# Non-local attention and whitening: a new table of steps for three engines, and two jobs given to the DMA queues

## What was changed

The functions of ScalarE, VectorE and GpSimd are called at other steps. In VectorE's loop the maximum now stands ahead of the residual of the same step. ScalarE makes one copy of the high part of phi in place of three, and a DMA from SBUF to SBUF makes the second. The running sum of y is an accumulating DMA issued by GpSimd. sigma is multiplied into w_out once.

```diff
-    MOMENT_STEPS = (13, 29, 45, 57)
+    MOMENT_STEPS = (13, 29, 45, 61)
+    XHI_STEPS = (4, 10, 14, 20, 26, 30, 34, 42)
+    PHI_STEPS = (6, 12, 16, 22, 24, 34, 36, 40)
...
+                dve.tensor_scalar(w_o[:, :], w_o[:, :], sig[:, 0:1], None, ALU.mult).then_inc(s_wscaled, 1)
...
+            project_at = {step: k for step, kind, k in items if kind == "project"}
+            def projected(q, steps, later=0):
+                image, step = divmod(q - later, STEPS)
+                if step not in steps:
+                    return None
+                return project_at.get(image * STEPS + PROJ_STEPS[steps.index(step)])
...
+                    def second_phi(k):
+                        buf, place = which(k)
+                        cols = slice(place * P, (place + 1) * P)
+                        sp.wait_ge(s_phihi, k + 1)
+                        sp.dma_start(phi[DA:2 * DA, buf, cols].bitcast(F32),
+                                     phi[0:DA, buf, cols].bitcast(F32)).then_inc(s_phi2[buf], 16)
...
                     if opening:
                         for k in range(4, TILES + 2):
                             load_xt(k)
+                        for k in range(TILES):
+                            second_phi(k)
+                        sp.wait_ge(s_phi2[0], 16 * TILES)
...
-                        _n, kind, k = at_step.get(q - 4, (None, None, None))
-                        if kind == "project" and k + 4 < loads:
+                        k = projected(q, XHI_STEPS, 2)
+                        if k is not None and k + 4 < loads:
                             load_xt(k + 4)
+                        k = projected(q, PHI_STEPS, 1)
+                        if k is not None:
+                            second_phi(k)
...
-                        act.copy(phi_hi[SHIFT:, k % 2, :], phi_pool[SHIFT:, k % 2, :]).then_inc(s_phihi, 1)
-                        act.wait_ge(s_phihi, k + 1)
-                        for m in range(2):
-                            act.copy(phi[m * DA:(m + 1) * DA, buf, cols],
-                                     phi_hi[SHIFT:, k % 2, :].bitcast(F32)).then_inc(s_phi, 1)
+                        act.copy(phi[0:DA, buf, cols], phi_pool[:, k % 2, :]).then_inc(s_phihi, 1)
...
                         # ScalarE's loop, after split_o and exponentiate
-                        for before in (1, 2, 3):
-                            _n, kind, k = at_step.get(q - before, (None, None, None))
-                            if kind == "chunk" and before == 1:
-                                exp_sum(k)
-                            elif kind == "turn_g" and before == 1:
-                                copy_g(k)
-                            elif kind == "project" and before == 1:
-                                theta_hi(k)
-                            elif kind == "project" and before == 2 and k + 2 < loads:
-                                split_x(k + 2)
-                            elif kind == "project" and before == 3:
-                                stack_phi(k)
+                        _n, kind, k = at_step.get(q - 1, (None, None, None))
+                        if kind == "chunk":
+                            exp_sum(k)
+                        elif kind == "turn_g":
+                            copy_g(k)
+                        elif kind == "project":
+                            theta_hi(k)
+                        k = projected(q, PHI_STEPS)
+                        if k is not None:
+                            phi_hi(k)
+                        k = projected(q, XHI_STEPS)
+                        if k is not None and k + 2 < loads:
+                            split_x(k + 2)
...
-                        dve.wait_ge(s_recip, t + 1)
-                        dve.tensor_scalar(scale[:, t % 2, :], recip[:, t % 2, :], sig[:, 0:1], None,
-                                          ALU.mult).then_inc(s_scale, 1)
...
                         # VectorE's loop
                         t, b = divmod(q, MB)
+                        _n, kind, k = at_step.get(q - 1, (None, None, None))
+                        if kind == "chunk":
+                            maximum(k)
                         if b in (3, 5) and t >= 1:
                             residual(t - 1, b // 5)
-                        if b == 5 and t >= 1:
+                        if b == 7 and t >= 1:
                             split_y(t - 1)
                         if b == 2:
                             weight_scale(t)
                         if b == 0 and t >= 1:
                             split_o(t - 1)
-                        for before in (1, 2, 4):
-                            _n, kind, k = at_step.get(q - before, (None, None, None))
-                            if kind == "chunk" and before == 1:
-                                maximum(k)
...
                         # GpSimd: sum_y, and its loop
-                        pool.tensor_tensor(y_sum[:, :, :], y_sum[:, :, :], y_val[:, t % 3, :, :],
-                                           ALU.add).then_inc(s_ysum, 1)
+                        pool.dma_start(y_sum[:, :, :], y_val[:, t % 3, :, :], accum_op=ALU.add).then_inc(s_ysum, 16)
...
-                        if b == 5 and t >= 1:
-                            split_y(t - 1)
-                        if b == 1 and t >= 2:
-                            sum_y(t - 2)
                         if q + SPLIT_AHEAD < last_q and is_split(q + SPLIT_AHEAD):
                             split_e(q + SPLIT_AHEAD)
-                        _n, kind, k = at_step.get(q - 3, (None, None, None))
-                        if kind == "project" and k + 2 < loads:
+                        if b == 6 and t >= 1:
+                            sum_y(t - 1)
+                        if b == 0 and t >= 2:
+                            split_y(t - 2)
+                        k = projected(q, XHI_STEPS, 1)
+                        if k is not None and k + 2 < loads:
                             split_x(k + 2)
-                    sum_y(tiles - 2)
+                    split_y(tiles - 2)
                     sum_y(tiles - 1)
+                    pool.wait_ge(s_ysum, 16 * tiles)
```

More of the change, by code:

```diff
@@ L107, in attention_whitening_kernel @@
         phi = sb("phi", [P, 2, M], F32R)
-        phi_pool = sb("phi_pool", [P, 2, P])
-        phi_hi = sb("phi_hi", [P, 2, P], F32R)
+        phi_pool = sb("phi_pool", [DA, 2, P])
         g_pool = sb("g_pool", [P, MB, P])
@@ L115, in attention_whitening_kernel @@
         total = sb("total", [P, TURNS, NC])
-        scale = sb("scale", [P, 2, NC])
         recip = sb("recip", [P, 2, NC])
@@ L133, in attention_whitening_kernel @@
         s_const0 = sem("s_const0")
+        s_ysum = sem("s_ysum")
+        s_wscaled = sem("s_wscaled")
         s_const = sem("s_const")
@@ L161, in attention_whitening_kernel @@
         s_phihi = isem("s_phihi")
-        s_phi = isem("s_phi")
+        s_phi2 = [isem("s_phi2_0"), isem("s_phi2_1")]
         s_philo = isem("s_philo")
@@ L176, in attention_whitening_kernel @@
         s_recip = isem("s_recip")
-        s_scale = isem("s_scale")
         s_y = isem("s_y")
@@ L180, in attention_whitening_kernel @@
         s_ylo = isem("s_ylo")
-        s_ysum = isem("s_ysum")
         s_mom = isem("s_mom")
@@ L227, in _ @@
                 dve.wait_ge(s_setup_dma, 16 * SETUP_LOADS)
+                dve.tensor_scalar(w_o[:, :], w_o[:, :], sig[:, 0:1], None, ALU.mult).then_inc(s_wscaled, 1)
+                dve.wait_ge(s_wscaled, 1)
                 tp = [(w_t[:, :, :], slice(k * DA, (k + 1) * DA)) for k in range(3)]
@@ L390, in _ @@
                         sp.wait_ge(s_row[k], 16 * NC * len(range(2 + k, rows, 2)))
+                        sp.wait_ge(s_phi2[k], 16 * TILES * len(range(2 - k, GROUP, 2)))
                 @block.tensor
@@ L446, in scores @@
                             done = TILES * (1 if opening else image)
-                            pe.wait_ge(s_phi, 2 * done)
+                            pe.wait_ge(s_phi2[image % 2], 16 * TILES * (1 if opening else (image + 1) // 2))
                             pe.wait_ge(s_philo, done)
@@ L563, in theta_hi, with phi_hi @@
                                  half_of("project", k)[0:SHIFT, 0:NT]).then_inc(s_th_hi, 1)
-                    def stack_phi(k):
+                    def phi_hi(k):
                         buf, place = which(k)
@@ L569, in stack_phi @@
                         act.wait_ge(s_phipool, k + 1)
-                        if k >= 2:
-                            act.wait_ge(s_philo, k - 1)
-                        act.copy(phi_hi[SHIFT:, k % 2, :], phi_pool[SHIFT:, k % 2, :]).then_inc(s_phihi, 1)
-                        act.wait_ge(s_phihi, k + 1)
-                        for m in range(2):
-                            act.copy(phi[m * DA:(m + 1) * DA, buf, cols],
-                                     phi_hi[SHIFT:, k % 2, :].bitcast(F32)).then_inc(s_phi, 1)
+                        act.copy(phi[0:DA, buf, cols], phi_pool[:, k % 2, :]).then_inc(s_phihi, 1)
```

(48 more changed lines are left out.)

## The program it belongs to

```python
# x: (16, 64, 64, 256) f32; per image N = 4096 pixels, M = 1024 pooled ones
theta = x @ w_theta                       # N x 32
phi = maxpool2x2(x @ w_phi)               # M x 32
g = maxpool2x2(x @ w_g)                   # M x 128
attn = softmax(theta @ phi.T, axis=-1)    # N x M
y = sigma * (attn @ g) @ w_out + x        # N x 256

f = y.T - mean                            # over all 16 * 4096 pixels, 256 channels
ff = (1 - EPS) * f @ f.T / (n - 1) + EPS * eye(256)
out = (inv(cholesky(ff)) @ f).T * gamma + beta
```

## The kernel as it stood

| what | us |
|---|---|
| median of 3 runs (2710.75 to 2711.45) | 2711.21 |
| the profiled execution's own time | 2711.1 |
| its span | 2709.4 |
| TensorE matmul busy (PE) | 2553.2 (94%) |
| VectorE busy (DVE) | 1920.3 (71%) |
| ScalarE busy (ACT) | 1756.6 (65%) |
| GpSimd busy (POOL) | 1471.1 (54%) |
| of it the running sum of y, `y_sum<-y_sum,y_val`, 128 instructions | 308.0 |

### Profiler output for the unedited kernel

One profiled execution on the slowest core, in us unless ns is written; L12 is line 12 of the kernel. 1 busy time (PEld: TensorE's weight loads), 2 busy tenths in 40 slices (PEclk: granted clock), 3 DMA queues, 4 the chain that ended last, 5 costly groups with the idle time before them and its releaser, 6 DMA issues. The chain is left out here.

```text
span 2709.4 us, 35436 instructions
## 1 busy us (share of the span) xinstructions
PE 2553.2 (94%) x10883; PEld 1837.4 (68%) x10883; DVE 1920.3 (71%) x2505; ACT 1756.6 (65%) x3091; POOL 1471.1 (54%) x1032
## 2 busy tenths in 40 slices
PE   5999999999999999999999999999999995899998
PEld 3666666666666666666666666666666663688887
DVE  7677777777777777777777777777777653566665
ACT  5667676767666676767667677676767660355555
POOL 3566666666666666666666666666656661111111
PEclk8999999999999999999999999999999996899999
DMA  2323233332323232323232323232322223699995
GB/s 83 109 86 96 91 94 94 90 98 75 110 73 103 84 102 86 102 86 102 86 102 86 102 79 108 79 97 83 101 78 79 78 71 140 220 358 355 356 356 216
DMA packets 167875, 338.18 MB, mean 125 GB/s; under 512 B 85280, under 2 KB 85664, under 8 KB 167712
## 3 DMA queue, kind: packets, MB, share of 16 engines
q1 hardware_dynamic: 149280, 269.09, 32.0%
q0 software_dynamic: 18432, 67.12, 6.1%
HBM read 201.66 MB, written 134.22 MB: 124 GB/s over the span
## 5 line engine op out<-in xcount | busy, mean ns | idle before, releaser
L588 ACT ACTIVATE dump<-ps_scores,neg_max 128x1024 bf16<-128x1024 f32 x512 | 570.2, 1114 | 402.0 <-DVE neg_max L689 399.3
L511 PE MATMUL ps_oy<-e_val,g_val 128*128 128x512 f32 x1536 | 786.1, 593 | 0.0
L596 ACT ACTIVATE e_val<-ps_st 128x512 f32<-128x512 f32 x1024 | 589.5, 597 | 261.3 <-PE ps_st L488 257.2
L689 DVE TENSOR_REDUCE neg_max<-ps_scores 128x1 fp32r<-128x1024 f32 x512 | 623.8, 1219 | 64.7 <-PE ps_scores L451 61.8
L451 PE MATMUL ps_scores<-phi,theta 96*128 96x512 f32 x1024 | 526.9, 596 | 6.2 <-ACT dump L588 6.2
L488 PE MATMUL ps_st<-theta,phi 97*128 97x512 f32 x1024 | 450.2, 440 | 52.8 <-ACT e_val L596 48.8
L796 POOL TENSOR_TENSOR x_lo<-x_raw,x_hi 128x1024 fp32r<-128x1024 f32 x126 | 300.2, 2383 | 318.0 <-ACT x_hi L557 318.0
L819 POOL TENSOR_TENSOR y_split<-y_val,y_split 128x1024 fp32r<-128x1024 f32 x127 | 304.3, 2396 | 224.1 <-DVE y_split L738 224.1
L451 PEld LDWEIGHTS ps_scores<-phi,theta 96*128 96x128 f32 x1024 | 195.7, 192 | 253.4 <-issue 234.6
L806 POOL TENSOR_TENSOR e_lo<-e_val,e_hi 128x512 fp32r<-128x512 f32 x256 | 341.4, 1333 | 20.5
L488 PEld LDWEIGHTS ps_st<-theta,phi 97*128 97x128 f32 x1024 | 192.5, 188 | 180.1 <-ACT e_val L596 116.8
(11 more groups left out here) (174 smaller groups left out, 4671.5 us busy)
## 6 DMA issues: line engine op xcount, KB each, us to landing
x_raw<-in_xT SPq DMA_DIRECT2D x128, 512.0 KB, 3.6
x_nat<-in_xN SPq DMA_DIRECT2D x128, 512.0 KB, 5.6
y_spill<-y_val SPq DMA_DIRECT2D x127, 512.0 KB, 2.9
theta<-y_spill SPq DMA_DIRECT2D x64, 512.0 KB, 6.3
y_split<-y_spill SPq DMA_DIRECT2D x64, 512.0 KB, 6.4
out<-y_val POOLq DMA_DIRECT2D x64, 512.0 KB, 6.1
out<-x_nat POOLq DMA_DIRECT2D x64, 512.0 KB, 6.1
theta<-neg_max SPq DMA_DIRECT2D x512, 0.5 KB, 3.2
```

The lines of the kernel that those rows point to most:

```text
L511: pe.matmul(acc, g_val[:, u, b, :], e_val[:, q % RING, :], start=first, stop=last).then_inc(s_av, 1)
L588: act.activation(dump[:, k % 2, :], half_of("chunk", k), ACT.Exp, bias=neg_max[:, t % TURNS, j:j + 1].bitcast(F32), accum_out=total[:, t % ...
L596: act.activation(e_val[:, q % RING, :], ps_st[:, q % 2, :], ACT.Exp).then_inc(s_e, 1)
L689: dve.tensor_reduce(neg_max[:, t % TURNS, j:j + 1], half_of("chunk", k), AX.X, ALU.max, negate=True).then_inc(s_max, 1)
```

## A guess before measuring

The prediction took TensorE as the bound (770.5 of 800 us busy). Stalls of 96 us less 65 us won back gave +31, plus 0 to 5 us; it put the sum at +29: 2740 us, range 2697 to 2772.

## On the chip

Change in run time: +6.9%.

The changed kernel takes 2897.68 us, median of 4 runs (2892.16 to 2903.97), against 2711.2 us: the ratio is 1.069, 95% interval 1.066 to 1.072. It is 186 us slower. The profiled execution has a span of 2902.3 us.

A forecast was written before the change was run, and what follows sets the result against it.

The forecast's parts named there:

- its waits, 78 us before: TensorE's waits in the image loop: 48.8 us for exponentials, 16.6 for a bank, 12.9 for the residual; the gain's ceiling.
- the new tables 65 of them: Image loop: moved cast and phi copies, fewer copies and sigma multiplies, and GpSimd relief win back about 65 of 78 us.
- the step that turns this around: Step b = 3: maximum ahead of first residual half stalls TensorE's second project_out half 1.2 us, 80 times, 96 us.
- the danger that the accumulating transfers delay the rows: A further danger: accumulating transfers delay the max rows that the transposed scores need; no size or chance given.
- the opening and the last transfer: The opening's phi transfers and the last accumulating transfer, hidden by nothing, add an estimated 0 to 5 us.

## Looking back

### Why the prediction was wrong

The prediction was 2740 us, slower by 29, with an upper bound of 2772. The kernel took 2898 us.

**What was right.** The kernel is bound by TensorE, and only its waits, 78 us before, could be won. The forecast gave the new tables 65 of them. With the maximum and the residual put back in their old order and the running sum back on GpSimd, the rest of the change took 2642.2 us, 69 us less than before, and the waits that had been 78 us were 19. The forecast also named the step that turns this around: VectorE takes the maximum ahead of the residual, and TensorE waits for the residual. It priced that at 80 stalls of 1.2 us, 96 us. With the accumulating transfer moved four steps away, the changed kernel took 2740.0 us and showed 80 such waits, 76 us in all.

**The main cause.** It is that order of VectorE's, and it costs far more than its stalls. Undoing it alone in the changed kernel gave 2664.5 us, 233 us less. Only 60 us of these are waits for the residual. The rest are two costs that it sets off:

- *The row maxima come late, 94 us.* Four transfers of 0.5 KB in each tile carry them to TensorE's operand `theta`. The residual's second half also runs behind a maximum now. By the timeline (all pairs of 300 us) a residual half ends 3.4 us after its product in the median; before, it was 1.4 us, and with only the order undone 1.0 us. The store of y waits for it, and SyncE works in order: store, load of x, four row transfers. SyncE waited for the maximum itself 60 times with the order undone and never in the changed kernel, where the store held it. In the median of the same 300 us the rows start 4.4 us after the product, and with the order undone 3.2 us. They fall in the middle of the traffic, and TensorE waits 112 us for them where it waits 18 us with the order undone.
- *The clock falls, 73 us.* I call clock loss one minus the granted clock, times the length, added up over the loop. The short stalls of up to 1.2 us did not lower TensorE's clock: with 80 of them and nothing else the clock loss was 4 us, as before. A wait of 2.66 us for rows was followed by 4 us at a granted 0.58, and 78 us were lost in all, against 5 us with the order undone. Without the accumulating transfer (2792.0 us) a wait of 2.34 us, and one like it in each image, still cost 44 us of clock over the loop.

**The step that failed.** The forecast took the order's cost as stalls times their length and took the 65 us off, as if waits add; it named the danger that the accumulating transfers delay the rows, but gave it no price and no place in the range, and it had no term for the clock. It looked at the first residual half alone and did not follow the second to the store and on to the rows.

Measured in pieces, taking 2642.2 us (sum on GpSimd, old order) as the base: the transfer at b = 6 alone +22, the new order alone +150, both together +256. So 84 us come only where the two meet, and the order by itself already costs 150 us in place of 96. Of these 97 are waits and 40 are clock; the clock falls behind one stall of about 2.5 us in each image. In the kernel with the transfer at b = 2 order and transfer together were +98, of which 76 are the stalls and 22 stand in no wait that I found. In the kernel before, the same transfer at b = 6 cost 40 us.

That the forecast's 2740 us is also what this last kernel of the new tables took, 2740.0, is partly luck: the stalls were 76 us and not 96. Nor do the forecast's own terms give its 29 us: 96 less 65 is 31, and with 0 to 5 us for the opening and the last transfer it is 31 to 36.

**Where the transfers meet.** The sum's transfer does not slow the other large ones (3.0 and 4.9 us to landing, 2.9 and 5.4 before), but a row of 0.5 KB takes 6.8 us to land where it took 3.1. The Trainium skill's page "DMA: Bandwidth & Descriptors", section "Queues, rings and completion order", says that each DMA engine takes turns between the queues it has work for, a packet at a time; by that rule a small transfer waits for its turn behind large packets even on another queue. The trace fits this: with the sum on GpSimd a row lands in 4.0 us, and with the sum's transfer at b = 2 also in 4.0 us. No run shows the turns themselves.

Late rows and slow rows are each cheap, and dear together. With the sum on GpSimd and the new order the rows start as late (4.4 us after the product), but four take 2.7 us to issue and one lands in 4.0: TensorE waits 1.2 us in all. With the transfer and the old order they take 4.2 us to issue and 6.2 to land, but they start at 3.2: 18 us. With both they start at 4.4, take 4.5 to issue and 6.8 to land: 112 us. And the queue's own order counts as well: with a load of x put behind the rows, and a copy of phi behind the store, their waits fell from 112 to 53 us and the time by 102 us. That these share the cause is shown; how much of a row's 6.8 us is its turn at the engines was not measured.

### What to carry to other kernels

When a call is moved ahead of another on one engine, follow both results to their last user, through stores and through whatever stands behind the store in an in-order queue; price the late user's traffic too, and not only the first wait. Small transfers that TensorE needs should be issued ahead of large ones and away from them in time: moving the 512 KB transfer of each tile by four steps was worth 158 us here, with the same bytes. And a wait that is cheap at 1.2 us can be dear at 2.4: treat stalls that may meet as one, and look at the granted clock before adding up waits.

### What the runs showed that was not expected

- The clock: 80 waits of up to 1.2 us in the loop left it at 1.00, and so did every one of the 88 waits of 1.2 to 1.7 us in the loops of the eight kernels, the opening left out. Of 87 waits from 1.7 us up, 66 were followed by a lower clock (0.50 to 0.72 in the next 5 us) and 21 were not. The shortest that was followed by a drop had 1.73 us; the longest that was not had 3.07 us, in the kernel before with the accumulating transfer. So the length of a wait does not decide alone, and what else does, no run shows. The loss over the loop was 78 us with 46 such waits, 44 with 15, 30 with 18 and 5 with 8.
- The accumulating transfer of 512 KB landed in 8.5 us among the other transfers, in 5.1 us at the same step of the kernel before and in 4.5 us at the quieter step, while plain loads of the same size hardly changed.
- The subtraction for g's low part on VectorE took 3.17 us beside GpSimd's work in the kernel with the sum on GpSimd, and 1.60 us in the changed kernel. In the stall at 1057.5 us the maximum and the residual stand right behind it. Why it took longer was not tested.
